# A three-part decoder layer rewritten: straight-line batches, decay on GpSimd, LayerNorm on ScalarE, splits read from PSUM, compact stacks

### What is the reference?

```python
x = x + attn(_layernorm(x))
    # scores = Q K^T / sqrt(8) + power_law_mask; softmax; 16 heads of width 8; then @ Wo + bo
    # power_law_mask: -0.25 * log(max(i - j, 1)) for j <= i, -inf for j > i
x = x + xattn(_layernorm(x), ctx_1024, ctx_1024, mask)
    # scores = scores - 10000.0 * (1.0 - mask); softmax over 77 keys
x = x + ffn(_layernorm(x))
    # scores = sigmoid(x @ gate.T); top 2, normalised, times 2.5
    # hmid = silu(g) * u; routed_out + shared_out
```

### What does the change do?

The diff replaces almost the whole program; the arithmetic stays. Its parts:

- The loop over batches becomes straight-line code; every wait is on a constant, and a small class counts the uses of each bank.
- All 40 decay tiles of a batch are multiplied by GpSimd; VectorE has none.
- The LayerNorm's apply becomes four ScalarE activations (scale and bias from columns) with the bias computed by VectorE; the values' bias is folded into the output bias, and the values are copied from PSUM by ScalarE.
- ScalarE writes only the first bf16 part of queries and keys; VectorE computes the remainder from PSUM.
- Stacks have 72 rows and then the rows of ones and maxima, no longer 96 zeroed rows. They are loaded in rows of 8 heads by 512; the first two groups of heads of batch 0 are loaded by themselves. Most weights are loaded behind them. The maxima's rows go from SBUF to SBUF in three transfers, without DRAM.
- Context keys and values of all batches are computed once, in batch 0.
- The mask is added by one matmul per tile of maxima, ahead of the scores.
- The first half of the attention output is turned earlier (slot 7), the experts' small stages use the two shared banks, and the down projection is accumulated expert by expert.

```diff
-POOL_TILES = (0, 3, 5, 8)
...
-            def decay_tiles(b, s):
-                for t in set_tiles(s):
-                    if on_pool(t):
-                        pool.wait_ge(exp_done, START + TILES * b + t + 1)
-                        pool.tensor_tensor(Ps[:, t % TPG, :], Ps[:, t % TPG, :], dec[:, kind_of(t), :],
-                                           ALU.mult).then_inc(dec_pool, 1)
+            def decay_tiles(b, s):
+                for t in set_tiles(s):
+                    pool.wait_ge(sc.freed((b, t)), sc.emptied((b, t)))
+                    pool.tensor_tensor(Ps[:, t % TPG, :], Ps[:, t % TPG, :], dec[:, kind_of(t), :],
+                                       ALU.mult).then_inc(dec_done, 1)
...
-            def s_decay(b, t):
-                if not on_pool(t):
-                    dve.wait_ge(exp_done, START + TILES * b + t + 1)
-                    dve.tensor_tensor(Ps[:, t % TPG, :], Ps[:, t % TPG, :], dec[:, kind_of(t), :],
-                                      ALU.mult).then_inc(dec_dve, 1)
...
             def s_values(b, s):
...
-                pe.wait_ge(dec_dve, START + DVE_N * b + applied_before(t1, False))
-                pe.wait_ge(dec_pool, START + POOL_N * b + applied_before(t1, True))
+                pe.wait_ge(dec_done, TILES * b + TPG * (s // 3) + SETS[s % 3][1])
...
-            def norm_apply(src, m, r, dst, steps, at, scale_sem, scale_at):
-                dve.wait_ge(steps, START + at + 2)
-                dve.wait_ge(scale_sem, START + scale_at)
-                for t in range(NT):
-                    last = dve.tensor_scalar(dst[:, t, :], src[:, t, :], m[:, t, 0:1], r[:, t:t + 1],
-                                             ALU.subtract, ALU.mult)
-                last.then_inc(steps, 1)
+            def s_norm_apply(b):
+                act.wait_ge(s_ln, 4 * b + 4)
+                act.wait_ge(s_rstd, b + 1)
+                if b:
+                    act.wait_ge(m_ready, m.written(("xnT", b - 1)))
+                for t in range(NT):
+                    last = act.activation(xn[:, t, :], xin[b % 2][:, t, :], ACT.Identity, bias=nmr[:, t:t + 1],
+                                          scale=rstd[:, t:t + 1])
+                last.then_inc(s_xn, 1)
...
-                    act.activation(qk_f[:, i, :], ps[:, :], ACT.Identity, bias=bcol[:, i:i + 1])
-                    act.activation(part[:, 0, :], ps[:, :], ACT.Identity, bias=bcol[:, i:i + 1])\
-                       .then_inc(mb_free[1 - i], 1)
+                    act.activation(part[:, 0, :], m.bank((name, b))[:, :], ACT.Identity, bias=bcol[:, i:i + 1])\
+                       .then_inc(s_p0, 1)
...
-                    dve.tensor_tensor(qk_r[:, i, :], qk_f[:, i, :], part[:, 0, :], ALU.subtract)\
-                       .then_inc(s_split, 1)
+                    dve.scalar_tensor_tensor(qk_r[:, i, :], m.bank(key)[:, :], bcol[:, i:i + 1], part[:, 0, :],
+                                             ALU.add, ALU.subtract).then_inc(m.freed(key), 1)
...
             def s_max(b, grp, n):
...
+                own = ps[:, 0:k * wd_].rearrange("p (h k) -> p h k", k=wd_)[:, :, wd_ - P:wd_]
+                mm(own, id_b[:, :], diag_b[:, 0:k, :], stop=False)
                 for i in range(k):
                     h = head(half, e, g0 + i)
-                    mm(mx_bank[n % 2][:, w * i:w * i + w], Qs[0:KM, h, P * qt:P * qt + P],
-                       Ks[0:KM, h, 0:w], stop=False)
-
-                    ins = mm(mx_bank[n % 2][:, w * i + w - P:w * i + w], id_b[:, :], diag_b[:, :],
-                             start=False)
+                    ins = mm(ps[:, wd_ * i:wd_ * i + wd_], Qs[0:QK, h, P * qt:P * qt + P], Ks[0:QK, h, 0:wd_],
+                             start=False)
...
-                sp.dma_start(mx_scr, mxT[:, :]).then_inc(max_row, 16)
-                sp.wait_ge(max_row, START + 128 * b + 32 * grp + 16)
-                sp.dma_start(Qs[ROWX:ROWX + NPART, heads(*GROUPS[grp]), :],
-                             mx_scr.rearrange("(i h) t -> i h t", h=4)).then_inc(max_row, 16)
+                for i in range(NPART):
+                    sp.dma_start(Qs[QK + i:QK + i + 1, heads(*GROUPS[grp]), :], mxT[4 * i:4 * i + 4, :])\
+                      .then_inc(max_row, 16)
...
+            def stack_half(dst, scr, row, at_, n, half):
+                cols = slice(H // 2 * N * half, H // 2 * N * (half + 1))
+                return dst[row:row + n, :, :].rearrange("p h t -> p (h t)")[:, cols], stack_rows(scr)[at_:at_ + n, cols]
...
+            parts_out(0)
+            first_stacks(0)
+            first_stacks(1)
+            stacks_in(0, 1)
...
-            dve.memset(Ks[0:ROWX, :, :].bitcast(F32), 0.0).then_inc(set_up, 1)
...
-            dve.memset(Ks[ROWX:P, :, :].bitcast(F32), TWO_ONES).then_inc(set_up, 1)
-            for stack in (Qx, Kx):
-                dve.memset(stack[ROWX:P, :, :].bitcast(F32), TWO_ONES)
...
-        with engine.Fori(1, B - 1) as b:
-            body(b)
...
+def run_slots(slot):
+    for s in range(B):
+        for i in range(SLOTS):
+            slot(i, s=s, c=s - 1 if s else None, e=s - 2 if s > 1 and i < HEAD else None)
```

More of the change, by code:

```diff
@@ L15 @@
-import struct
 from contextlib import ExitStack
@@ L38 @@
 NPART = 3
+HW = H * DK // 2
 QK = NPART * NPART * DK
[L40 to L44, removed]
+KS = QK + NPART
+KX = QK + NPART
+KXS = KX + NPART
 SCALE = float(DK) ** -0.5
@@ L191, in max_group, with max_stage, __init__, new @@
     grp = i // 3 + 1 + (i % 3 == 2)
[L192 to L210, removed]
-    with engine.Fori(1, B - 1) as b:
-        body(b)
-    body(B - 1, last=True)
-    for i in range(HEAD, SLOTS):
-        slot(i, c=B - 1)
+    return s + grp // NG, grp % NG
+def max_stage(i, s):
+    return not (s == B - 1 and i >= SLOTS - 4)
+def run_slots(slot):
+    for s in range(B):
+        for i in range(SLOTS):
+            slot(i, s=s, c=s - 1 if s else None, e=s - 2 if s > 1 and i < HEAD else None)
+    for i in range(SLOTS):
+        slot(i, c=B - 1, e=B - 2 if i < HEAD else None)
     for i in range(HEAD):
         slot(i, e=B - 1)
-POOL_N, DVE_N = applied_before(TILES - 1, True), applied_before(TILES - 1, False)
+class Ring:
+    def __init__(self, banks, ready, free):
+        self.banks, self.ready, self.free, self.uses = banks, ready, free, {}
+    def new(self, key):
+        self.uses[key] = len(self.uses)
+        return self.uses[key] // len(self.banks)
+    def bank(self, key):
+        return self.banks[self.uses[key] % len(self.banks)]
+    def freed(self, key):
+        return self.free[self.uses[key] % len(self.banks)]
+    def written(self, key):
+        return self.uses[key] + 1
+    def emptied(self, key):
+        return self.uses[key] // len(self.banks) + 1
 def decoder_layer(nc, x, ctx_in, mask, w, bias_cols, bias_rows, wgu, wd, gate, squares, decay, sel, iota,
@@ L361, in decoder_layer @@
         mask_out = sem("mask_out")
[L362 to L367, removed]
+        mask_rows = sem("mask_rows")
+        kscr_out = sem("kscr_out")
+        xk_in = sem("xk_in")
+        qscr_out = sem("qscr_out")
+        xq_in = sem("xq_in")
+        xmax_row = sem("xmax_row")
+        y_out = sem("y_out")
+        pre_pool = sem("pre_pool")
+        ones_in = sem("ones_in")
+        consts = sem("consts")
+        mask_step = sem("mask_step")
@@ L456, in stacks_in, with key_rows @@
-            def stacks_in(b, half):
-                if not first(b):
-                    sp.wait_ge(sc_ready, START + TILES * b - TILES // 2 * (1 - half))
-                sp.wait_ge(scr_out, START + 48 * b + 48)
+                sp.wait_ge(s_split, 4 * b + 4)
+                sp.dma_start(k_scr.rearrange("i r t -> r i t"), k_part[:, :, :]).then_inc(scr_out, 16)
+            def key_rows():
+                for s in range(NPART):
+                    yield DK * NPART * s, DK * s, DK * (NPART - s)
+                    if s:
+                        yield DK * (NPART * s + NPART - s), 0, DK * s
@@ new lines, in stacks_in @@
+            def stacks_in(b, half):
+                if b:
+                    sp.wait_ge(sc_ready, sc.written((b - 1, TILES // 2 * (half + 1) - 1)))
+                sp.wait_ge(scr_out, 32 * (b + 1))
+                for s in range(NPART):
+                    sp.dma_start(*stack_half(Qs, q_scr, DK * NPART * s, 0, DK * NPART, half)).then_inc(stack_in[half], 16)
+                for row, at_, n in key_rows():
+                    sp.dma_start(*stack_half(Ks, k_scr, row, at_, n, half)).then_inc(stack_in[half], 16)
@@ new lines, in x_keys @@
+            def x_keys():
+                sp.wait_ge(kx_split, 3)
+                sp.dma_start(kx_scr.rearrange("i r t -> r i t"), kx_part[:, :, :]).then_inc(kscr_out, 16)
+                sp.wait_ge(mask_step, 5)
+                sp.dma_start(mask_scr.rearrange("i (b k) -> b i k", k=NK), mask_b[:, :, :]).then_inc(mask_out, 16)
+                sp.wait_ge(kscr_out, 16)
+                for row, at_, n in key_rows():
```

(182 more changed lines are left out.)

1435 lines of the change are left out of this document (659 added, 776 removed).

### Where does the old version spend its time?

One profiled execution on the slowest core, in us unless ns is written; L12 is line 12 of the kernel. 1 busy time (PEld: TensorE's weight loads), 2 busy tenths in 40 slices (PEclk: granted clock), 3 DMA queues, 4 the chain that ended last, 5 costly groups with the idle time before them and its releaser, 6 DMA issues. The chain is left out here.

```text
span 594.5 us, 7783 instructions
## 1 busy us (share of the span) xinstructions
PE 392.6 (66%) x2342; PEld 192.9 (32%) x2348; DVE 373.3 (63%) x877; ACT 184.0 (31%) x341; POOL 128.9 (22%) x143
## 2 busy tenths in 40 slices
PE   0416757776666696776755887876877757646366
PEld 0212323333233333432533323432542233430134
DVE  5456877687667768595468667485786357350363
ACT  0200434343322473322312462222325612104220
POOL 3250541243321222320221222231211300000000
PEclk9955977697658699587857598578977977876889
DMA  6171002331042303100503204100500000310000
GB/s 168 65 175 33 3 21 87 70 69 34 27 100 73 86 5 70 32 3 0 142 2 100 58 3 81 20 1 1 123 4 12 2 7 12 81 44 8 0 0 19
DMA packets 24418, 27.36 MB, mean 46 GB/s; under 512 B 9888, under 2 KB 22420, under 8 KB 22932
## 3 DMA queue, kind: packets, MB, share of 16 engines
q1 hardware_dynamic: 22520, 25.78, 17.9%
q10 hardware_dynamic: 1864, 1.18, 0.7%
HBM read 19.34 MB, written 7.61 MB: 45 GB/s over the span
## 5 line engine op out<-in xcount | busy, mean ns | idle before, releaser
L881 DVE TENSOR_REDUCE mx<-bank 128x1 f32<-128x384 f32 (+3 forms) x176 | 107.7, 636 | 83.3 <-PE bank L1178 74.2
L593 POOL TENSOR_TENSOR Ps<-Ps,dec 128x512 f32<-128x512 f32 x64 | 83.1, 1298 | 297.4 <-ACT Ps L673 297.4
L673 ACT ACTIVATE Ps<-bank 128x512 f32<-128x512 f32 x160 | 92.7, 600 | 155.0 <-PE bank L1178 145.9
L1178 PE MATMUL bank<-Ks,Qs 96*128 96x128 bf16 (+3 forms) x256 | 83.3, 367 | 40.3 <-DMA Ks<-k_scr 19.6
L905 DVE TENSOR_TENSOR Ps<-Ps,dec 128x512 f32<-128x512 f32 x96 | 74.4, 791 | 15.1 <-ACT Ps L673 15.1
L1178 PE MATMUL bank<-Qs,Ks 99*128 99x512 bf16 (+3 forms) x256 | 71.4, 356 | 13.2 <-DMA Qs<-mx_scr 5.2
L1178 PE MATMUL bank<-diag_b,id_b 128*128 128x128 bf16 x256 | 59.2, 255 | 0.0
L1178 PE MATMUL bank<-Ps,Vs 128*32 128x256 f32 (+3 forms) x512 | 57.3, 553 | 1.0 <-DVE Ps L905 0.9
L1178 PE MATMUL bank<-xeT,wgu_sb 128*128 128x512 f32 x80 | 53.2, 795 | 5.6 <-ACT atT L641 2.1
L1178 PEld LDWEIGHTS bank<-Ks,Qs 96*128 96x128 bf16 x256 | 28.5, 111 | 81.6 <-issue 36.0
L724 ACT ACTIVATE Px<-bank 128x512 f32<-128x512 f32 x64 | 36.0, 598 | 25.4 <-PE bank L1178 25.4
(11 more groups left out here) (149 smaller groups left out, 463.3 us busy)
## 6 DMA issues: line engine op xcount, KB each, us to landing
Qs<-q_scr SPq DMA_DIRECT2D x24, 192.0 KB
Ks<-k_scr SPq DMA_DIRECT2D x24, 192.0 KB
Qx<-qx_scr SPq DMA_DIRECT2D x12, 384.0 KB
q_scr<-q_part SPq DMA_DIRECT2D x4, 384.0 KB, 2.6
k_scr<-k_part SPq DMA_DIRECT2D x4, 384.0 KB, 3.3
qx_scr<-qx_part SPq DMA_DIRECT2D x4, 384.0 KB, 2.5
k_scr<-k_part SPq DMA_DIRECT2D x4, 256.0 KB, 3.5
out<-yo SPq DMA_DIRECT2D x4, 256.0 KB, 3.3
```

Source lines behind the costliest of these rows:

```text
L593: pool.tensor_tensor(Ps[:, t % TPG, :], Ps[:, t % TPG, :], dec[:, kind_of(t), :], ALU.mult).then_inc(dec_pool, 1)
L673: act.activation(Ps[:, t % TPG, :], sc_bank[t % 2][:, :], ACT.Exp, scale=SCALE)\
L881: dve.tensor_reduce(mx[:, qt, g:g + k], mx_bank[n % 2][:, 0:k * w].rearrange("p (h k) -> p h k", k=w), axis=AX_X, op=ALU.max, negate=True) ...
L1178: return pe.matmul(dst, lhsT, rhs, start=start, stop=stop, skip_group_check=True)
```

### What were the times without the change?

| | us |
|---|---|
| median of 3 runs | 596.87 (595.33 to 597.8) |
| span of the profiled execution | 594.5 |
| TensorE matmuls busy | 392.6 (66%), 2342 instructions |
| TensorE weight loads busy | 192.9 (32%), 2348 |
| VectorE busy | 373.3 (63%), 877 |
| ScalarE busy | 184.0 (31%), 341 |
| GpSimd busy | 128.9 (22%), 143 |
| DMA | 24418 packets, 27.36 MB, of which 22420 packets are under 2 KB |

### Faster or slower?

The edit cost 2.0% of the run time.

The changed kernel takes 608.24 us (603.79 to 610.67) against 597.18 us for the kernel before in the same runs: a ratio of 1.0201, 95% interval 1.0149 to 1.0253. It is 2% slower.

What follows compares the result with a forecast made beforehand. The prediction took TensorE and VectorE, handing each other two banks at a time, to bound the kernel. It summed 597 - 37 (steady part) - 14 (front) - 2 (tail) = 544 us, range 512 to 580 us.

Steps and rivals of the forecast that it cites:

- the steady part: Long middle stretch, 425 us, where four batches overlap; predicted to lose 37 us, to 390 us.
- the front: Opening 50 us with little matmul; fewer memsets and per-group stacks loaded ahead of the weights were to give back 14 us.
- the tail: The end that empties the pipe; context work done once and the earlier first half were to give perhaps 2 us.
- a third of TensorE's 117 us idle comes back: Steady part: relieving VectorE of decays and LayerNorm applies was to return 37 us, including some 8 for fewer mask matmuls.
- waits for other VectorE results: Steady part: TensorE's waits for VectorE results besides the maxima, claimed to add about as much as 35.8 and 18.0 us.
- GpSimd can carry the whole decay: Steady part: GpSimd takes all 160 decays at 1298 ns, 208 us, about half of 390 us, so it keeps up.
- The strongest way to the other side: Steady part: late GpSimd sets, VectorE slowed; 48 sets each cost TensorE 1.5 us, about 616 us; chance of slower 0.09.
- Fewer mask matmuls: Steady part: 176 mask matmuls instead of 256 (59.2 us), same columns, were to give some 8 us, inside the 37.

### Why was the prediction wrong?

The prediction was 544 us, 53 us faster; the kernel takes 608.2 against 597.2 us, 1.0149 to 1.0253 times as long. By its three terms it expected 37 us off the steady part, 14 off the front and 2 off the tail. From the two profiles the steady part grew by 22.2 us, the front shrank by 11.6 and the tail grew by 0.5.

**The main cause of the slowdown is the compact stacks.** They make matmuls smaller in rows (72 and 75 for 96 and 99) and in keys (77 for 128), and with these TensorE is granted a lower clock: 0.706 in the mean, for 0.779 before. In the stretch from 200 to 230 us, where cross-attention's scores and values run, it is busy all the time at 0.50, its lower level of 1.2 GHz. With 128 keys and 96 rows put back in the changed kernel, and nothing else, the mean clock was 0.791 and the time 581.4 us: the sizes cost 26.8 us (25 by the ratios), more than the whole loss of 11. With the smaller matmuls alone put into the kernel before, the clock fell to 0.748 and that kernel became 1.62% slower (0.94 to 2.3%). The number of streamed columns, by which the prediction took the cost of the mask matmuls, did not change in either of these. The prediction put no term for the clock. Why smaller operands come with a lower clock no run shows.

The Trainium skill, "TensorE: Matmul & The Clock Gate" (section "What's actually happening"), says that the clock follows how busy TensorE has been. This trace does not agree with that alone: 30 us of unbroken matmuls stayed at the lower level, and the same stretch with larger matmuls and more gaps had 0.90.

**A second cause is the decay on GpSimd.** With the compact sizes kept and six of ten decay tiles given back to VectorE, the kernel took 592.8 us, and the clock of the same stretch was 0.84. So the sizes do not set the clock alone, and undoing either cause takes the loss away. The two do not add up: with the sizes put back first, the decay split was worth only some 6 us (577.0 beside 581.4, intervals overlapping). That the one works partly through the other, by way of the clock, fits these times but was not shown.

Point by point:

- *TensorE and VectorE bound the steady part, so with VectorE relieved a third of TensorE's 117 us idle comes back, 37 us.* This is the step that failed. In the same 425 us the idle time fell from 117.1 to 111.1 us, and the matmuls took 6.1 us more. From the first score matmul of self-attention to the last, the kernel took 414.4 us and takes 436.6. Even with 128 keys and 96 rows back, and the mean clock at 0.791, it took 415.4 (46.1 to 461.5 us), and with the decays given back to VectorE as well 410.0: moving them to GpSimd bought nothing there, on balance with what it cost VectorE's short steps. TensorE's waits for the maxima at weight loads were 35.8 us and are 35.2, although VectorE lost 53 us of work and idles 133.4 us ahead of its maxima, for 74.2. With the 74 us of decays back on VectorE and everything else as changed, these waits were 40.5 us, and 17.2 for 14.8 at matmuls, so VectorE's backlog is worth some 8 us of them. The rest reads as the hand-over of two banks, tile by tile, which was not tested by itself. New waits came instead: for the stack of cross-attention queries 9.0 us became 30.9, for the split maxima 7.9 became 19.1. The prediction also took waits for other VectorE results to be about as long as those for the maxima; in the steady part they were 64.6 us against 17.3 at matmuls and 70.5 against 31.2 at weight loads.
- *GpSimd can carry the whole decay.* As throughput this held: 200.3 us forecast as 208, and TensorE waited for it only 1.0 us at matmuls and 3.4 at weight loads. What the sum left at nothing is its effect on VectorE. A step of VectorE on 16 columns, 0.17 us by itself, takes up to 1.2 us beside a decay tile; the four steps that split the maxima went from 17.7 to 45.8 us, in a chain on which the next scores hang.
- *The strongest way to the other side, 616 us: GpSimd delivers sets of tiles late and slows VectorE, and each of 48 sets makes TensorE wait 1.5 us longer.* The side was right and the time within 8 us, but the size was luck: the 1.5 us came from no row, the waits for GpSimd's tiles came to 1.0 and 3.4 us in all, and the larger cause, the sizes and the clock, was not in it. That GpSimd would slow VectorE was right.
- *The front gives 14 us.* Nearly right: the first score matmul of self-attention came 11.6 us earlier.
- *Fewer mask matmuls give 8 us; the tail 2.* With the sizes and the decay split restored the 176 mask matmuls took 49.9 us instead of 59.2, so the term was right as busy time. The tail's 121.7 us became 122.2.

On the slow short steps the Trainium skill, "SBUF — State Buffer" (section "Who interferes with whom"), says that VectorE and GpSimd share one pair of ports as an exclusive lock: a VectorE instruction with two SBUF inputs contends with a GpSimd instruction that reads SBUF, a copy or cast in a two-port mode contends with GpSimd, and the one that issues first keeps the pair for its whole length while the other is blocked. The trace agrees: three such steps in a row took 1.19 us each, starting 1.23 and 1.22 us apart, with GpSimd's tiles at 1.23 us.

What stays open: why the queries' stack is waited for longer. The wait was 30.7 to 39.4 us in every run of the new program, with sizes and decay restored or not. The first batch's transfers, in rows of 16 KB instead of 1 KB, still take 10.0 us from issue to first use (163.5 to 173.5 before, 156.3 to 166.3 after); the order of the steps ahead of them was changed too, and neither was tried by itself.

### What carries over to other kernels?

Trimming padding from matmul operands saved no time on TensorE where the streamed columns stayed (the score matmuls of self-attention had a median of 326 ns with 99 rows and of 328 with 75), and it can cost the clock: look at the granted clock of the stage, not at its busy share. Before relieving an engine, see whether the other waits for its backlog or for a hand-over; if the engine idles between two items that the other waits for, a hand-over is the likelier reading. And moving work to GpSimd can be paid by VectorE's short instructions that read SBUF.

### What was not expected of the hardware?

- TensorE stayed at 0.50 for 30 us while busy 100% with matmuls of 72 to 78 rows and, in part, 77 columns of weights, among others of full size; with 96 to 102 rows and 128 columns the same stretch had 0.90 at a busy share of 71% (21.18 of 30 us). With the small sizes kept and the decay split between VectorE and GpSimd it had 0.84 at 78% (23.32 of 30 us).
- Matmuls of unchanged size slowed with the others when only some were made smaller: the values of self-attention, at 512 columns, took 861 ns for 773.
- Weight loads of the cross-attention's scores took longer with 77 columns of weights than with 128: 112 ns at the least and 142 in the median in the changed kernel, for 94 and 98 in the kernel before.
- A VectorE instruction of 16 columns took 1.19 us beside GpSimd's 1.23 us tile, seven times its 0.17 us.
